# A feed-forward block's gate and up products in the seven-product form for the second block too, and an earlier table load

## The diff under test

FFN block 1 leaves the direct form and becomes the first of 13 blocks in the seven-product form (`blk` 0; it has no down tiles among its products). Its weights are made ready in the attention's last unit. Its fourth gate product goes to a bank of its own (`D`) and is added by DVE. The two down pieces of the first pair are dequantised by DVE behind block 0's additions, and split by POOL behind block 1's weights. Both pass through the same row of `work`. At the start of the kernel, ACT's table load stands before `scale(1)`, and one `xt_hi` and one `xt_lo` step change places with `q_hi` and `q_lo` steps.

```diff
-SEVEN_FROM = 1
-BLOCKS = 2 * (PAIRS - SEVEN_FROM)
+FIRST_BLOCK = 1
+BLOCKS = NI - FIRST_BLOCK
...
@@ Seven.dequantise
         if kind == DOWN:
-            dve.wait_ge(sh.w_split, self.index_of(blk - 1, DOWN) + 1)
+            dve.wait_ge(sh.w_split, (self.index_of(blk - 1, DOWN) if blk >= 0 else self.index_of(0, GATE)) + 1)
...
@@ Seven.products
+        pe.wait_ge(self.s_split, 2 * blk + 2)
         if blk:
-            pe.wait_ge(self.seven_mid, 2 * blk)
+            fifth()
+            sixth()
         else:
             pe.wait_ge(sh.sums_in, 3 * 4 * 16)
+            sixth()
+            fifth()
...
-        pe.wait_ge(self.copied, 3 * blk + 3)
-        self.product(pe, blk, G2, a, False, self.t_of(T4))
+        if blk:
+            pe.wait_ge(self.copied, 3 * blk + 3)
+            self.product(pe, blk, G2, a, False, self.t_of(T4))
+        else:
+            self.product(pe, blk, G2, self.D, True, self.t_of(T4))
         pe.wait_ge(self.added, 3 * blk + 2)
         self.product(pe, blk, S4, self.C, False, self.b_of(1, 1))
...
@@ ffn_block, PE
-            for e in range(EARLY_PRODUCTS, 4):
-                gate_up(0, e)
             for blk in range(BLOCKS):
...
@@ ffn_block, ACT
+                if blk == 0:
+                    sv.copy(act, blk, 1)
+                    sv.hi_up(act, 1)
+                    sv.copy(act, blk, 2)
+                    sv.hi_gate(act, 1)
+                    sv.hi_s(act, 1, 0)
+                    sv.silu_gate2(act, blk)
+                    sv.silu_gate1(act, blk)
+                    sv.hi_s(act, 1, 1)
+                    sv.hi_down(act, -1)
+                    sv.hi_down(act, blk)
+                    continue
...
@@ ffn_block, POOL
                 if blk + 1 < BLOCKS:
                     sv.lo_up(pool, blk + 1)
                     sv.lo_gate(pool, blk + 1)
+                if blk == 0:
+                    sv.lo_down(pool, -1)
                 if blk < BLOCKS:
                     sv.lo_down(pool, blk)
...
@@ ffn_block, DVE
                 if blk:
                     sv.middle(dve, blk - 1, 0, mid_split)
...
                 sv.dequantise(dve, blk + 1, GATE)
-                accumulate(n, 4 * ii)
-                accumulate(n, 4 * ii + 1)
-                sv.dequantise(dve, blk, DOWN)
+                for t in (0, 1) if n else ():
+                    accumulate(n, 4 * ii + t)
+                if blk:
+                    sv.dequantise(dve, blk, DOWN)
                 sv.add_gate2(dve, blk)
-                accumulate(n, 4 * ii + 2)
-                accumulate(n, 4 * ii + 3)
+                if blk == 0:
+                    sv.add_gate1(dve)
+                    sv.dequantise(dve, -1, DOWN)
+                    sv.dequantise(dve, blk, DOWN)
+                for t in (2, 3) if n else ():
+                    accumulate(n, 4 * ii + t)
...
@@ attention_block, ACT at the start
             centre(1)
+            act.wait_ge(root_done, 2)
+            act.activation(preload[:, 0:1], first[1][:, 0:1], ACT.Exp)
             hi_of_roped(0, 0, 0)
             scale(1)
             hi_of_roped(0, 0, 1)
-            act.wait_ge(root_done, 2)
-            act.activation(preload[:, 0:1], first[1][:, 0:1], ACT.Exp)
             hi_of_roped(0, 0, 2)
             hi_of_x(1, range(0, 2))
             hi_of_roped(0, 0, 3)
+            hi_of_roped(0, 0, 4)
             hi_of_x(1, range(2, GROUP))
-            hi_of_roped(0, 0, 4)
...
@@ attention_block, DVE at the start
-            lo_of_x(1, range(0, 1))
+            lo_of_x(1, range(0, 2))
             dve.wait_ge(rope_hi, 5)
             hi, lo = rope_target(0, 4)
             dve.tensor_tensor(lo, by_group(row_of(0, 0, 4), 4), hi.bitcast(F32), ALU.subtract).then_inc(rope_split, 1)
-            lo_of_x(1, range(1, GROUP))
+            lo_of_x(1, range(2, GROUP))
```

More of the change, by code:

```diff
@@ L118 @@
 FIRST = [(GATE, 0), (UP, 0)]
-IN_BODY = [(GATE, 1, 0), (UP, 1, 0), (DOWN, 0, 0), (UP, 0, 1), (GATE, 0, 1), (DOWN, 1, 0)]
-EARLY = 3
+IN_BODY = [(UP, 1, 0), (GATE, 1, 0), (UP, 0, 1), (GATE, 0, 1), (DOWN, 0, 0), (DOWN, 1, 0)]
 EARLY_LOADS = 5
-EARLY_PRODUCTS = 2
 EARLY_MIDDLES = 2
@@ L190, in load_next @@
         wait(eng, sh.scaled, k - sh.RING + 1)
-        self.fetch(eng, s, kind, SEVEN_FROM * 2 + blk)
+        self.fetch(eng, s, kind, FIRST_BLOCK + blk)
     def down_target(self, n, ii):
@@ L209, in lo, with pair_of @@
         pool.tensor_tensor(lo, self.sh.dq(at % Shared.DQ), hi.bitcast(F32), ALU.subtract).then_inc(self.sh.w_split, 1)
-SEVEN_FROM = 1
-BLOCKS = 2 * (PAIRS - SEVEN_FROM)
+FIRST_BLOCK = 1
+BLOCKS = NI - FIRST_BLOCK
+def pair_of(blk):
+    return divmod(blk + FIRST_BLOCK, 2)
 U1, U2, G2, S1, S2, S3, S4 = range(7)
@@ L312 @@
 class Seven:
-    A, B, C = (0, 3), 1, 2
+    A, B, C, D = (0, 3), 1, 2, 4
     DONE_P1, DONE_P2, DONE_P5, DONE_P6, DONE_P7, DONE_P4, DONE_P3 = range(1, 8)
@@ L327, in __init__ @@
         self.t_hi = sb("t_hi", [P, 4, 2, 512], F32R)
-        pair_of = lambda which: [sb(f"seven_{which}_{part}", [P, 7, 2, P], F32R) for part in ("hi", "lo")]
+        parts_of = lambda which: [sb(f"seven_{which}_{part}", [P, 7, 2, P], F32R) for part in ("hi", "lo")]
+        even = parts_of("even")
         with ExitStack() as over:
             self.res = over.enter_context(nc.sbuf_tensor("res", [P, TT, HID], F32))
-        even = pair_of("even")
         self.s = sb("s_parts", [P, 4, 2 * P])
-        odd = pair_of("odd")
+        odd = parts_of("odd")
         self.w_hi, self.w_lo = (even[0], odd[0]), (even[1], odd[1])
@@ L353, in __init__ @@
         self.added = sem("added")
+        self.gate1_added = sem("gate1_added")
         self.seven_silu = sem("seven_silu")
@@ L358, in index_of @@
     def index_of(blk, kind):
-        n, ii = SEVEN_FROM + blk // 2, blk % 2
+        n, ii = pair_of(blk)
+        if kind == DOWN and n == ii == 0:
+            return FfnWeights.index(0, 4)
         if kind == DOWN:
@@ L363, in index_of, with row @@
         ahead = 0 if kind == UP else 1
-        return FfnWeights.index(n, ahead) if ii else FfnWeights.index(n - 1, 3 + ahead)
-    def row(self, kind):
-        return self.gate_row[:, :] if kind == GATE else self.sh.work[:, self.ROW_UP if kind == UP else self.ROW_DOWN, :]
+        return FfnWeights.index(n, ahead) if ii else FfnWeights.index(n - 1, (2 if n == 1 else 3) + ahead)
+    def row(self, kind, blk):
+        if kind == GATE and blk:
+            return self.gate_row[:, :]
+        return self.sh.work[:, self.ROW_UP if kind == UP else self.ROW_DOWN, :]
     def bank(self, i):
@@ L384, in dequantise @@
         else:
-            dve.wait_ge(sh.w_split, FfnWeights.index(SEVEN_FROM - 1, 1) + 1)
-        row = self.row(kind)
+            dve.wait_ge(sh.w_split, FfnWeights.index(0, -1) + 1)
+        row = self.row(kind, blk)
         dve.tensor_tensor(row, w, z, ALU.subtract).then_inc(sh.zero_off, 1)
@@ L398, in hi_up @@
             act.wait_ge(self.made, 7 * (blk - 1))
-        act.activation(self.part(self.w_hi, blk, U1, U2), self.row(UP), ACT.Copy).then_inc(self.sh.w_hi_done, 1)
+        act.activation(self.part(self.w_hi, blk, U1, U2), self.row(UP, blk), ACT.Copy).then_inc(self.sh.w_hi_done, 1)
     def hi_gate(self, act, blk):
         act.wait_ge(self.sh.scaled, self.index_of(blk, GATE) + 1)
-        act.activation(self.part(self.w_hi, blk, G2, G2), self.row(GATE)[:, 256:512], ACT.Copy).then_inc(self.sh.w_hi_done, 1)
+        act.activation(self.part(self.w_hi, blk, G2, G2), self.row(GATE, blk)[:, 256:512], ACT.Copy).then_inc(self.sh.w_hi_done, 1)
     def hi_s(self, act, blk, i):
@@ L412, in hi_down @@
         act.wait_ge(self.sh.scaled, self.index_of(blk, DOWN) + 1)
-        n, ii = SEVEN_FROM + blk // 2, blk % 2
-        act.activation(self.fw.down_target(n, ii)[0], self.row(DOWN), ACT.Copy).then_inc(self.sh.w_hi_done, 1)
+        n, ii = pair_of(blk)
+        act.activation(self.fw.down_target(n, ii)[0], self.row(DOWN, blk), ACT.Copy).then_inc(self.sh.w_hi_done, 1)
     def split(self, pool, blk, first, last, value, done):
@@ L421, in lo_up @@
         pool.wait_ge(self.sh.w_hi_done, self.index_of(blk, UP) + 1)
-        self.split(pool, blk, U1, U2, self.row(UP), self.sh.w_split)
+        self.split(pool, blk, U1, U2, self.row(UP, blk), self.sh.w_split)
     def lo_gate(self, pool, blk):
-        sh, up, gate, s = self.sh, self.row(UP), self.row(GATE), self.s
+        sh, up, gate, s = self.sh, self.row(UP, blk), self.row(GATE, blk), self.s
         upper, lower = slice(0, 256), slice(256, 512)
@@ L444, in lo_down @@
         k = self.index_of(blk, DOWN)
-        hi, lo = self.fw.down_target(SEVEN_FROM + blk // 2, blk % 2)
+        hi, lo = self.fw.down_target(*pair_of(blk))
         pool.wait_ge(self.sh.w_hi_done, k + 1)
-        pool.tensor_tensor(lo, self.row(DOWN), hi.bitcast(F32), ALU.subtract).then_inc(self.sh.w_split, 1)
+        pool.tensor_tensor(lo, self.row(DOWN, blk), hi.bitcast(F32), ALU.subtract).then_inc(self.sh.w_split, 1)
```

(90 more changed lines are left out.)

1 line of the change is left out of this document (added).

## The computation

```python
xn = layernorm(x)                                # x: 2 x 512 x 512, float32
s = attention(xn, wq, wk, wv, wo)                # 32 query heads, 8 key heads of 128, window of 128
# weights of the feed-forward part: (integer - zero) * scale, in groups of 128 rows
gate, up = silu(xn @ gate_proj), xn @ up_proj    # 512 x 1792 each
g = silu((gate * up) @ down_proj)                # 1792 x 512
return x + s * g
```

## Baseline

| | |
|---|---|
| time, median of 3 runs | 874.14 us (873.73 to 875.39) |
| the profiled execution | 873.9 us, span 872.0 us |
| granted TensorE clock | 1.000 |
| PE busy | 860.2 us (99%) |
| DVE, ACT, POOL busy | 674.2 (77%), 493.3 (57%), 578.0 us (66%) |
| chain that ended last | PE 90%, DVE 3%, ACT 2%, POOL 2% |
| PE's longest waits | 2.1 us for `xt_lo` of DVE, 1.5 for the idle products' data, 1.0 for `y`, 0.8 for `xt_hi` |

### One profiled run, no edit

One profiled execution on the slowest core, in us unless ns is written; L12 is line 12 of the kernel. 1 busy time (PEld: TensorE's weight loads), 2 busy tenths in 40 slices (PEclk: granted clock), 3 DMA queues, 4 the chain that ended last, 5 costly groups with the idle time before them and its releaser, 6 DMA issues.

```text
span 872.0 us, 14447 instructions
## 1 busy us (share of the span) xinstructions
PE 860.2 (99%) x4340; PEld 725.1 (83%) x4340; DVE 674.2 (77%) x1264; ACT 493.3 (57%) x1322; POOL 578.0 (66%) x500
## 2 busy tenths in 40 slices
PE   8999999999999999999999999999999999999997
PEld 6788888888888888888888888888888888888886
DVE  8887777867686777778776878778765888989876
ACT  4766555655656566656556555665574444444443
POOL 4575566666675776667666757764446887888865
PEclk9999999999999999999999999999999999999999
DMA  8121010030003012100311030115374564655542
GB/s 260 30 60 37 26 49 25 26 97 25 27 19 108 24 36 84 36 24 24 96 36 36 14 95 24 36 48 154 89 206 121 144 181 134 177 150 170 157 133 96
DMA packets 94851, 72.25 MB, mean 83 GB/s; under 512 B 4192, under 2 KB 80480, under 8 KB 94816
## 3 DMA queue, kind: packets, MB, share of 16 engines
q1 hardware_dynamic: 94096, 70.70, 27.7%
q10 hardware_dynamic: 720, 1.11, 0.3%
HBM read 63.41 MB, written 8.39 MB: 82 GB/s over the span
## 4 chain that ended last, share of the span: by engine, by line
PE 90%; DVE 3%; ACT 2%; POOL 2%; DMA 1%; issue 1%; SPq 1%; DVEq 0%; POOLq 0%
PE ps L38 29%; PE ps L39 29%; PE ps L40 29%; PE ps L1099 3%; DMA work<-L_attn_wq 1%; POOL w_lo L983 1%; PE ps L1079 1%; ACT probs L1242 1%; DVE ps L1507 0%; ACT q_hi L1225 0%; POOL work L1379 0%; POOL pt_lo L1373 0%; DVE kept L1540 0%; DVE work L1509 0%; DVE work L1503 0%
## 5 line engine op out<-in xcount | busy, mean ns | idle before, releaser
L38 PE MATMUL ps<-xt_hi,w_lo 128*128 128x512 f32 x412 | 164.1, 398 | 0.4 <-POOL w_lo L209 0.4
L39 PE MATMUL ps<-xt_lo,w_hi 128*128 128x512 f32 x412 | 161.3, 392 | 0.0
L40 PE MATMUL ps<-xt_hi,w_hi 128*128 128x512 f32 x412 | 160.5, 390 | 0.0
L1373 POOL TENSOR_TENSOR pt_lo<-kept,pt_hi 128x512 fp32r<-128x512 f32 x112 | 143.1, 1298 | 25.2 <-ACT pt_hi L1253 24.8
L1368 POOL TENSOR_TENSOR q_lo<-work,q_hi 128x512 fp32r<-128x512 f32 x63 | 81.6, 1295 | 90.9 <-ACT q_hi L1225 90.9
L1242 ACT ACTIVATE probs<-ps,neg_max 128x128 f32<-128x128 f32 x256 | 90.7, 366 | 42.9 <-DVE neg_max L1527 42.9
L1253 ACT ACTIVATE pt_hi<-kept 128x512 fp32r<-128x512 f32 x112 | 69.1, 633 | 65.7 <-DVE kept L1540 65.7
L38 PE MATMUL ps<-wo_hi,o_lo 128*128 (+1 forms) x256 | 99.7, 390 | 0.1
L39 PE MATMUL ps<-wo_lo,o_hi 128*128 (+1 forms) x256 | 99.6, 389 | 0.0
L40 PE MATMUL ps<-wo_hi,o_hi 128*128 (+1 forms) x256 | 99.6, 389 | 0.0
L1248 ACT ACTIVATE probs<-probs,inv 128x128 f32<-128x128 f32 x256 | 81.6, 389 | 17.8 <-DVE inv L1532 17.8
(11 more groups left out here) (174 smaller groups left out, 2235.0 us busy)
## 6 DMA issues: line engine op xcount, KB each, us to landing
work<-L_attn_wq SPq DMA_DIRECT2D x32, 256.0 KB, 2.8
work<-L_attn_wo SPq DMA_DIRECT2D x32, 256.0 KB, 2.6
work<-L_ffn_gate_w SPq DMA_DIRECT2D x14, 256.0 KB, 3.5
work<-L_ffn_gate_z SPq DMA_DIRECT2D x14, 256.0 KB, 4.6
work<-L_ffn_gate_s SPq DMA_DIRECT2D x14, 256.0 KB, 5.8
work<-L_ffn_up_w SPq DMA_DIRECT2D x14, 256.0 KB, 3.2
work<-L_ffn_up_z SPq DMA_DIRECT2D x14, 256.0 KB, 4.0
work<-L_ffn_up_s SPq DMA_DIRECT2D x14, 256.0 KB, 4.6
```

What stands on the lines that cost most here:

```text
L38: pe.matmul(out, stat[1], mov[0], start=first, stop=False, skip_group_check=grown)
L39: pe.matmul(out, stat[0], mov[1], start=False, stop=False, skip_group_check=grown)
L40: return pe.matmul(out, stat[0], mov[0], start=False, stop=last, skip_group_check=grown)
L1373: pool.tensor_tensor(pt_lo[:, w, :], kept[:, w, :], pt_hi[:, w, :].bitcast(F32), ALU.subtract).then_inc(pt_split, 1)
```

## Measured

The kernel now needs 0.62% more time.

The changed kernel took 880.51 us (median of 4 runs, 880.05 to 880.94) beside 873.93 us for the kernel before (median of 4, 873.57 to 875.39). By the medians it is 6.6 us slower, 0.1 us above the forecast range (880.4 us). The ratio on record is smaller than that of the two medians (1.0075): 1.0062, with an interval of 1.0044 to 1.008, which is 5.4 us (3.8 to 7.0).

A forecast was written before the change was run, and what follows sets the result against it. The prediction took PE (TensorE), busy 99% of the span, to bound the kernel; its terms, -1.4 - 1.1 + 0.3 + 6.4 = +4.2 us, gave 878.4 us, range 876.6 to 880.4, with slower at 0.87.

The forecast's parts named there:

- Removed matmuls: In block 1, six of 48 matmuls go, at 0.23 us each: 1.4 us less.
- Block 1's last product: With no down tiles to cover block 1's chain, its last product waits for a copy and an addition, about 0.3 us.
- The start: At the kernel's start, about 1.1 us goes of PE's 2.08 us wait for the second `xt_lo`.
- The wait for the middle: At the next block's second product, PE waits 6.4 us for DVE's first middle, which stands behind both down dequantisings.
- release PE at 682.6: a wait of 6.4 us: Next block's second product: row free near 680.4, then two dequantising steps and the middle, about 0.7 us each.
- Nothing later on PE has slack to give it back: After the 6.4 us wait at the next block's second product, no later part of PE's work recovers the loss.

## Afterwards

### Why the prediction was right on the direction and short by the clock

**Removed matmuls: held.** The prediction took 1.4 us for six of 48 matmuls. Block 1's 42 matmuls start 0.23 us apart in the changed kernel, so 1.36 us went.

**Block 1's last product: held.** The forecast was 0.3 us of waiting for a copy and an addition that no down products cover, and 0.3 us it cost.

**The start: held at its place, half kept in that trace.** The forecast was 1.1 us off the wait ahead of the first scores, because one more `xt_lo` tile goes ahead of a `q_lo` that waits for ScalarE. The scores start 0.97 us earlier, and in the changed kernel's timeline of VectorE the `q_lo` has no idle time ahead of it any more:

```profile
30.65 0.68 DVE L1617 TENSOR_TENSOR q_lo<-work,q_hi 128x512 fp32r<-128x512 f32 x1
```

At the end of the attention 0.57 us of it was left in that trace. The edits at the start alone, in the kernel before, took 872.79 us: 1.0 us less than the runs of the kernel before on that chip at a mean granted clock of 0.998 or more (873.75 us), and 3.0 us less than its runs at 0.994 to 0.996 (875.81 us).

**The wait for the middle: held.** The forecast was 6.4 us at the next block's second product: it overwrites a bank that must first have been read by VectorE's middle (the product of silu(gate) and up), the middle stood behind the dequantising of two pieces of down weights, and the second of these needed the row that GpSimd would only free behind all of the next block's weights. Measured: VectorE idle for 4.35 us until that split ended at 679.70, the middle at 681.15, and TensorE's second product at 681.88, 6.44 us late. TensorE was ready and was released each about 0.7 us earlier than forecast (675.44 for 676.1, 681.88 for 682.6), as the attention had ended 0.57 us earlier, so the difference held.

This wait, with the slow matmuls behind it, is the main cause of the slowdown: 6.44 and 2.06 us of the losses. With the first down piece put back into the attention and all else of the change kept, the ratio went from 1.0062 to 0.9999, and the stretch from the end of the attention to the end of the kernel from 214.5 to 209.3 us.

**The step that failed: "release PE at 682.6: a wait of 6.4 us", taken as the whole cost.** It priced only the time until TensorE is released and let the matmuls behind it run 0.23 us apart. They ran 0.43 us apart until 686.2, at a granted clock of 0.50, and that cost 2.06 us. The missing term is nearly the whole distance between the +4.2 us that was forecast and the +6.6 measured; the smaller gain of the start, 0.57 in place of 1.1 us, is the other part. That idleness made the clock fall was tested: with 27 products of no use put into the wait the clock stayed at 1.00, VectorE and GpSimd went through the same chain, and the kernel took 878.23 in place of 880.51 us. The Trainium skill, page "TensorE: Matmul & The Clock Gate", Part 1, says that the gate has only two states, 1.2 and 2.4 GHz, and that matmuls of 512 columns follow each other every 426.7 ns in the lower one; the trace agrees, with 0.42 to 0.43 us and a granted clock of 0.50.

**"Nothing later on PE has slack to give it back": held.** The earlier end of the attention (-0.57), the matmuls removed (-1.36), block 1's last product (+0.3), the wait (+6.44) and the half clock (+2.06) sum to +6.9 us, which is the difference of the two spans, 878.9 and 872.0 us.

**What lay beneath.** Making the wait for the middle go does not make the change pay. The stretch from the end of the attention to the end of the kernel was 207.0 us before and 214.5 with the change. A row of its own for the first down piece, so that the second no longer waits for GpSimd, left 3.3 us of the wait and a stretch of 211.2 us. The first down piece ahead of the next block's weights in all queues gave four waits, 4.2 us in sum, and 211.1. The middle ahead of the second dequantising (with the row of its own) moved the wait to the first down product, 4.25 us with the clock down again, and 214.4. Even with the first down piece in the attention 209.3 us remain, 2.3 more than before, although six matmuls are gone.

Counted by the starts of the matmuls, that last run loses 0.3 us at block 1's last product, 0.9 at the product that waits for the middle, 1.5 at the first down product and 0.7 at a later one that waits for a copy of ScalarE, against the 1.36 saved. The middle still stands behind one dequantising. The other two waits follow GpSimd's queue: the split of the middle that the first down product needs ends near 681.7, and the product starts at 681.78; the copy stands behind a rounding for which ScalarE waited 3.72 us, until GpSimd had made a sum. In the kernel before, TensorE came to its first down product 2.1 us after GpSimd had ended the down split, the last that this product needed of GpSimd:

```profile
677.21 1.75 POOL L447 TENSOR_TENSOR w_lo<-work,w_hi 128x512 fp32r<-128x512 f32 x1
681.10 0.39 PE L38 MATMUL ps<-w_hi,mid_lo 128*128 128x512 f32 x1
```

That this slack is what the shorter block 1 and the work moved behind the attention use up is argued from these rows; no run took work off GpSimd in this stretch.

### What to carry to other kernels

When an operation moves behind another in a helper engine's queue, follow what stands behind it in every queue that shares its buffer: here one row, reused by two pieces, tied VectorE's next middle to the end of GpSimd's chain. Before matmuls are taken out of a stage, read how much slack the helper engines have there: here GpSimd had 2.1 us ahead of the first down product, and 1.36 us of matmuls saved were lost again even with the first down piece left in the attention. And price a long wait of TensorE with the slow matmuls behind it: here four waits of 4.2 us in sum left the clock at 1.00, while one of 4.25 us cost 2.8 us more in slow matmuls.

### What the runs showed of the hardware

In the traces kept, the granted clock fell to 0.50 with single waits of TensorE of 3.3, 4.2 and 6.3 us. It stayed at 1.00 with the one of 2.08 us at the start of the kernel before, and with two of 1.5 us a few microseconds apart. With the wait of 3.3 us the first matmuls behind it still ran at full speed, and the slow ones began 1.3 us later. The price was 8 to 14 slow steps, 1.5 to 2.8 us each time.

That a wait of 2.08 us never costs the clock is not shown. In the experiments the kernel before had 44 runs of 872 to 878 us, and 16 of them had a mean granted clock of 0.994 to 0.997. The 34 runs of the kernels with a shorter wait at the start (0.5 to 1.1 us in their traces) and none above 1.5 us later on all had 0.998 to 1.000. No trace of a run of the kernel before at the lower mean was kept.

A dequantising step of VectorE, both inputs and the output in SBUF, takes 0.69 us while GpSimd is idle and in most rows 1.1 to 1.7 us while GpSimd splits; GpSimd's splits then take up to 1.7 us in place of 1.3. VectorE's middle, one input of which is in PSUM, took 0.68 us beside such a split. The Trainium skill, page "SBUF — State Buffer", section "SBUF: two separate sides", says that these two engines share a port pair as an exclusive lock, held for the whole instruction, and that a VectorE operation with two SBUF inputs takes it against a GpSimd operation that reads SBUF. The traces agree with that, with 0.69 beside 1.63 us for the same operation of 128x512. In these rows, work moved from one of the two to the other, or beside it, lengthened both.
